# Subtracting score maxima in the transposed layout: one 128-column matmul per group in place of two of 64 columns

### What does this kernel compute?

```python
scores = jnp.einsum('bhqd,bhkd->bhqk', q, k) * scale
attn = jax.nn.softmax(scores, axis=-1)
out = jnp.einsum('bhqk,bhkd->bhqd', attn, v)
```

### What was edited?

The loop over the two halves e of the output partitions is dropped. One matmul per group takes the 32 x 128 weights of both halves and writes all 128 partitions of its bank. The tile shape on the array becomes 32 x 128 for these matmuls, while those of the scores stay at 32 x 64.

```diff
         def subtract_maxima(pe, k, scored):
 
-            for e in range(2):
-                for g in scored:
-                    nc.tensor.matmul(psT[g % 2][64 * e:64 * e + 64, :], maxsel[rows_of(g), e, :],
-                                     maxT[rows_of(g), k % 2, :, :, :].rearrange("p n h q -> p (n h q)"), start=True, stop=False)
+            for g in scored:
+                nc.tensor.matmul(psT[g % 2][:, :], maxsel[rows_of(g), :, :].rearrange("p e m -> p (e m)"),
+                                 maxT[rows_of(g), k % 2, :, :, :].rearrange("p n h q -> p (n h q)"), start=True, stop=False)
```

### What does the profiler show before the change?

How to read it: one execution, slowest core, us unless ns; L and a number is a source line. 1 busy time by engine, 2 the same in 40 slices (tenths; PEclk the granted TensorE clock), 3 DMA queues, 4 the chain that set the end, 5 groups by cost and what they waited for, 6 DMA issues and landing times.

```text
span 227.0 us, 8347 instructions; the slowest of 8 cores (224.1 to 227.0 us)
## 1 busy us (share of the span) xinstructions
PE 212.5 (94%) x3495; PEld 152.2 (67%) x3495; DVE 149.8 (66%) x415; ACT 132.5 (58%) x259; POOL 121.3 (53%) x169
## 2 busy tenths in 40 slices
PE   8799999999999999999999999979999898888895
PEld 5456667677677767687677757668677666656653
DVE  4254767788888788775866447794788138754633
ACT  2633568787666679776656527464467227672052
POOL 8378898888889888987543110341640056320100
PEclk9999999999999999999999889999999999999999
DMA  5543545434534000000000000000000000000000
GB/s 104 140 150 95 147 139 151 96 113 138 146 118 118 4 3 3 4 3 3 3 3 6 0 3 3 3 0 0 3 3 3 3 0 3 0 0 3 0 3 23
DMA packets 3349, 9.87 MB, mean 43 GB/s; under 512 B 368, under 2 KB 880, under 8 KB 3312
## 3 DMA queue, kind: packets, MB, share of 16 engines
q1 hardware_dynamic: 3312, 9.34, 14.7%
HBM read 9.21 MB, written 0.13 MB: 41 GB/s over the span
## 4 chain that ended last, share of the span: by engine, by line
PE 64%; DVE 15%; POOL 6%; ACT 6%; issue 4%; DMA 4%; SPq 0%; POOLq 0%; ACTq 0%; DVEq 0%
PE psO L1875 13%; PE psS L1811 9%; PE psT L1820 6%; PE psK L341 6%; PE psV L1798 3%; PE psS L341 3%; DMA x<-x_tiles 2%; PE psQ L341 2%; PE psK L334 2%; DMA w_A<-weights_A 2%; PE psV L1903 2%; PE psK L1772 2%; PE psO L448 2%; POOL kx L2068 1%; PE psT L341 1%
## 5 line engine op out<-in xcount | busy, mean ns | idle before, releaser
L1635 DVE TENSOR_REDUCE maxes<-psS 128x16 f32<-128x1024 f32 x32 | 39.0, 1219 | 16.6 <-PE psS L1811 16.5
L1811 PE MATMUL psS<-kx,qT 32*64 32x256 f32 x512 | 35.3, 388 | 0.2 <-DVE maxes L1635 0.2
L2068 POOL TENSOR_TENSOR kx<-kT,w_A 128x1024 f32<-128x1024 f32 x15 | 28.4, 1893 | 11.7 <-ACT kT L2000 11.6
L1820 PE MATMUL psT<-qx,kT 32*64 32x256 f32 x512 | 33.6, 375 | 0.0
L2079 POOL TENSOR_TENSOR qx<-qT,w_A 128x1024 f32<-128x1024 f32 x16 | 30.3, 1893 | 2.4 <-PE psT L1820 2.4
L2008 ACT ACTIVATE shifted<-psT 128x1024 f32<-128x1024 f32 x16 | 16.4, 1022 | 12.4 <-PE psT L1820 12.3
L1588 ACT ACTIVATE xn<-x,in_shift,in_rstd 128x128 f32<-128x128 f32 x32 | 14.0, 485 | 16.2 <-POOL in_shift L1581 12.7
L2008 ACT ACTIVATE probs<-psT 128x1024 f32<-128x1024 f32 x16 | 16.4, 1023 | 10.2 <-PE psT L1820 10.1
L1820 PEld LDWEIGHTS psT<-qx,kT 32*64 32x64 f32 x512 | 20.3, 131 | 2.7
L1811 PEld LDWEIGHTS psS<-kx,qT 32*64 32x64 f32 x512 | 16.2, 131 | 6.4 <-issue 3.2
L1875 PEld LDWEIGHTS psO<-vbd,probs 128*64 128x64 f32 x512 | 16.2, 138 | 5.5 <-issue 5.5
(11 more groups left out here) (355 smaller groups left out, 463.9 us busy)
## 6 DMA issues: line engine op xcount, KB each, us to landing
w_D<-weights_D SPq DMA_DIRECT2D x4, 477.5 KB, 3.8
w_F<-weights_F SPq DMA_DIRECT2D x3, 512.0 KB, 3.7
context<-ctx_T SPq DMA_DIRECT2D x2, 512.0 KB, 4.4
w_D<-weights_D SPq DMA_DIRECT2D x2, 477.0 KB, 4.2
w_C<-weights_C SPq DMA_DIRECT2D x2, 418.5 KB, 3.3
x<-x_tiles SPq DMA_DIRECT2D x1, 768.0 KB, 5.0
w_C<-weights_C SPq DMA_DIRECT2D x1, 419.0 KB, 3.6
w_A<-weights_A SPq DMA_DIRECT2D x1, 329.0 KB, 4.6
```

What stands on the lines that cost most here:

```text
L1635: nc.vector.tensor_reduce(maxes[:, k % 2, 2 * half:2 * half + 2, 0:2 * HG], psSS[:, :].rearrange("p (g r m) -> p g r m", g=2, m=S), AX.X, ...
L1811: last = nc.tensor.matmul(psS[g % 2][o:o + 64, (b // 2) * 256:(b // 2) * 256 + 256], qT4[rows_of(g), k % 4, batch(b)], kx2[rows_of(g), k % ...
L1820: last = nc.tensor.matmul(psT[g % 2][64 * e:64 * e + 64, n * 256:n * 256 + 256], kT4[rows_of(g), k % 4, batch(b)], qx2[rows_of(g), k % 2, ...
L2068: nc.gpsimd.tensor_tensor(kx2[:, k % 2, :, :], bc(kT4[:, k % 4, :], 1, HG), bc(w("headmask"), 2, TOK), ALU.mult).then_inc(t.kx.sem, 1)
```

### What were the times without the change?

| what | us |
|---|---|
| time, median of 3 runs | 227.88 |
| the profiled execution's own time | 228.81 |
| its span on the slowest core | 227.0 |
| TensorE matmul (PE) busy | 212.5 |
| TensorE weight load (PEld) busy | 152.2 |
| VectorE (DVE) busy | 149.8 |
| ScalarE (ACT) busy | 132.5 |
| GpSimd (POOL) busy | 121.3 |
| L1828, maxima: 128 matmuls of 32x64 weights, 512 columns each | 13.1 |
| L1811, natural scores: 512 matmul instructions | 35.3 |
| L1820, transposed scores: 512 matmul instructions | 33.6 |

### Faster or slower?

The edit cost 7.6% of the run time.

The kernel with the 128-column matmuls takes 245.74 us (median of 4 runs, 245.66 to 245.8) against 227.88 us: ratio 1.0764, 95% interval 1.0735 to 1.0793. It is slower by 17.9 us. (A fourth run of the kernel before, at 251.63 us, was disturbed and is left out.)

The account below looks back on a forecast made before the run. TensorE was taken to bound the kernel: 29 x 0.77 + 3 x 0.34 = 23 us of added block time, counted as 19 us on 227.9, gave 247 us, range 228 to 252.

Parts of the forecast that it names:

- TensorE sets the pace, so that its loss reaches the end: Attention pipeline, 50 to 70 us: TensorE busy all 20.00 us, so a block's gain or loss reaches the end nearly one for one.
- No column time is saved, as the four 64-column matmuls already ran side by side: Maxima of a block: one round before and after; only the issue of two instructions saved, some 0.01 us, together under 1 us.
- A change of shape costs 0.17 us: On TensorE, where tile shape changes: a 0.13 us gap, then a first round of 0.26 instead of 0.215 us; estimated 0.17 us.
- The natural scores ahead of the maxima lose their overlap, 0.43 us: In each block with natural scores, their two rounds must end before the maxima instead of running beside other matmuls: 0.43 us.
- 0.77 us per block: 0.43 us of overlap and two changes of 0.17 us: Added TensorE time in each of the 29 of 32 blocks that have natural scores: 0.77 us.
- Two more changes, 0.34 us, in the three blocks without natural scores too: The 3 of 32 blocks without natural scores also change shape twice more, adding 0.34 us each.
- The discount from 23 to 19 us: Cut to the summed loss: in first blocks TensorE also waits for others, and part of the natural scores may still overlap.
- The strongest way to the other side: Not slower if the array takes 32x128 beside 32x64 on other rows without draining: 227.5 us; within 2% had chance 0.24.

### Why was the prediction right?

It forecast 247 us, in a range of 228 to 252 us, and 245.74 us was measured.

The main cause, shown: matmuls of another tile shape do not run beside those in front of them, and their weights are not loaded ahead. The maxima at 32x128 stand between scores at 32x64, so the edit put two more changes of shape into each of the 29 blocks of score matmuls that begin with natural scores (a block is the run of score and maxima matmuls between two other products), and one more into each of the 3 that do not. A block with natural scores grew from 1.25 to 1.93 us. On one core with a granted clock of 1.000 in both profiles the 29 blocks together grew by 18.1 us and the 3 by 0.4 us, and its whole span by 18.3 us. With the maxima in another foreign shape, four matmuls of 32 columns, the kernel took 246.54 us, as slow as with one of 128; with the wide matmuls moved to the start of the block, where the shape changes in any case, it took 230.93 us. The Trainium skill says in "TensorEngine Tiling (Array Packing)", section Key Properties: "Changing tiling mode (not just tile) drains the TensorE". The traces here agree: at the start of the wide matmuls in the middle of a block the weight load, which otherwise runs about 0.2 us ahead, was idle 0.39 us and started together with its matmul.

Step by step:

- **TensorE sets the pace, so that its loss reaches the end.** Right. It was busy 20.00 of 20 us from 50 to 70 us before and after. On the core at a clock of 1.000 in both profiles the blocks grew by 18.5 us together and the span by 18.3 us.
- **No column time is saved, as the four 64-column matmuls already ran side by side.** Right. The two wide ones take one round as well, 384 ns each against 398 ns; what goes is 64 instructions. The prediction put them at under 1 us together; no run measured that alone.
- **A change of shape costs 0.17 us.** Right in size. With the maxima at the start of the block, the wide form takes 1.37 us and the 64-column form 1.20 us, and the only difference is one change of shape: 0.17 us. From the block of the changed kernel it comes out a little smaller: seven rounds of 0.215 us are 1.505 us, and the rest of its 1.93 us, over three changes, is 0.14 us each. The last three blocks, which have no natural scores, agree: one more change, from 1.20 to 1.34 us.
- **The natural scores ahead of the maxima lose their overlap, 0.43 us.** Right. From the wide form at the start of the block to the wide form in the middle the block grows by 1.93 - 1.37 = 0.56 us. That is two rounds of 0.215 us, 0.43 us, and one more change of 0.13 to 0.14 us.
- **0.77 us per block: 0.43 us of overlap and two changes of 0.17 us.** A little too much: 0.68 us was measured. The 0.43 us held, so the excess lies in the two changes, which took 0.25 us together over the kernel before. That kernel's own block was not the shortest possible: its maxima started 0.09 us late, and with them at the start it took 1.20 in place of 1.25 us.
- **Two more changes, 0.34 us, in the three blocks without natural scores too.** Wrong, and small: where no natural scores stand ahead of the maxima, the change into them takes the place of one that was there before. These blocks grew by 0.14 us each, 0.4 us in all, where the sum had 1.0 us.
- **The discount from 23 to 19 us.** 17.9 us was measured. Of its two reasons one did not hold: no natural scores overlapped with the maxima any more. The other did: in some blocks of the kernel before TensorE waited, and the longer blocks of the new kernel cover these waits. 29 x 0.68 + 0.4 us would be 20.1 us. On the core at a clock of 1.000 the blocks grew by 18.5 us, as some of them had lasted longer than 1.25 us before, two of them 2.07 and 1.71 us; in the first of these two the maxima waited until ScalarE had read psT. From the 18.3 us by which that core's span grew to the 17.9 us between the two times, 0.4 us are left. They fit the granted clock of the slowest core, which was below 0.999 in 8 of 13 runs of the kernel before on the experiments' chip and in one of 4 of the new kernel, but this was not isolated.

So the mechanism and its main terms were right. That the forecast came within 1.3 us has some luck in it: its own sum of 23 us would have given 251 us, and the cut to 19 us was a judgement, in part for a reason that did not hold.

The strongest way to the other side was that the array takes 32x128 beside 32x64 on other rows without emptying. In these traces the wide maxima always ran alone, and so did maxima of 32x32.

### What carries over to other kernels?

When small matmuls run side by side on parts of the array, the tile shape of all of them is one resource: fewer, larger matmuls of another shape cost a stop at the start and at the end (0.13 to 0.17 us each here) and the overlap of everything they cut off (0.43 us here). Count rounds, not instructions: four matmuls that start together are one. Where a shape must differ, put it next to a place where the shape changes anyway: with that alone 17.9 us of loss shrank to 2.8 us (230.93 against 228.09 us).

### What did the runs show beyond that?

**A shorter block, but a longer kernel.** With the 64-column maxima moved to the start, the block shrank by 0.05 us, and the time still rose by 1.5 us (229.55 against 228.09 us). Two things stand behind this. First, TensorE waited elsewhere: on core 3, at a clock of 1.000, its waits for ScalarE to finish `probs`, which frees psT for the next maxima, grew from 0.2 to 1.8 us between 24 and 136 us, and the span went only from 225.5 to 225.3 us. Second, the clock: in 7 of the ten runs the slowest core had a mean granted clock of 0.985, and these cores took 227.5 to 228.8 us, while in 13 runs of the kernel before on the same chip no core was below 0.989. Over all cores with a clock of 0.999 or more, the median span was 224.7 us, and 225.4 us in the kernel before. So the new order is not slower by itself; the time rose with the cores whose clock fell. A smaller dip can be seen in the kernel before on core 1, in the windows view (columns as above, the clock is third from the end):

```profile
124.00:127.00 3.00, 2.60 (x53) 2.03 (x53) 2.85 (x10) 2.31 (x4) 0.92 (x2) 1.00 0.00 0
127.00:130.00 3.00, 3.00 (x48) 2.40 (x40) 0.23 (x1) 1.94 (x4) 0.00 (x0) 0.81 0.00 0
130.00:133.00 3.00, 3.00 (x29) 1.65 (x32) 1.42 (x8) 0.00 (x0) 0.44 (x2) 0.62 0.02 5
133.00:136.00 3.00, 3.00 (x64) 1.87 (x57) 1.17 (x4) 1.53 (x2) 0.48 (x1) 1.00 0.00 0
```

The granted clock falls from 1.00, the level of 2.4 GHz, to a mean of 0.81 and then 0.62, so that part of these 6 us ran at the level of 1.2 GHz, right after 3 us in which TensorE was busy for 2.60 us only. Core 0 was busy for the same 2.60 us there and kept 1.00. Core 1's span was 227.0 us, that of core 3, at a mean clock of 1.000, 225.5 us. What decides between the two, and why the dips were more frequent with the earlier maxima, was not tried.

**Matmuls on different tiles do not always start in program order.** In the kernel before the maxima started at 63.62 us, and four of the eight natural instructions that stand ahead of them in the program at 63.79 us. Of this order the Trainium skill says, in "TensorE: Matmul & The Clock Gate", section The mechanism, that matmuls are strictly first in, first out; the starts recorded here differ, and the measurement decides. It is this overlap of the maxima with natural scores ahead of them that the other shape took away.
